# One graph-attention edge phase: three stages in a row, or one stage that does all three

### What does this kernel compute?

```python
logits = jnp.sum(q[dst] * k_j, axis=-1) / np.sqrt(C)        # k_j = k[src] + e, v_j = v[src] + e
m = jax.ops.segment_max(logits, dst, num_segments=n)
ex = jnp.exp(logits - m[dst])
denom = jax.ops.segment_sum(ex, dst, num_segments=n)
alpha = ex / denom[dst]
agg = jax.ops.segment_sum(alpha[..., None] * v_j, dst, num_segments=n)
```

### Which lines change?

`edges_2` takes the place of `edges_2a`, `segment_max` and `edges_2b`. A group's k, v, scores, maxima, exponentials, messages, sums and quotients are made in one pipeline of 15 steps; v stays in on-chip memory, in a ring of 12. Segment maxima inside a group come from a forward and a backward scan of 512 elements, for four groups at a time (4 x 8 = 32 lanes); masks of the segment borders are prepared in the ranking stage near the kernel's start and stored 8 times each. A running maximum goes from group to group; the carried sum is scaled by the exponential of a difference of maxima. The one-hot columns for the sums are made on ScalarE as Relu(1 - |column - rank|) instead of by VectorE's comparison. `e` and `q_p` have one buffer each in PSUM instead of two, the sums have one set instead of two. The matmuls of the sums and the spreading of q are the same in number and shape.

```diff
-        v_edge = dram("v_edge", [groups, P, GE])
-        logit_t, max_t = dram("logit_t", [tiles, H2, P]), dram("max_t", [tiles, H2, P])
...
+        reset_tab, open_tab = dram("reset_tab", [groups, H2, GE]), dram("open_tab", [groups, H2, GE])
...
+                            chain(dve.memset(reset_s[:], 0.0))
+                            chain(dve.tensor_tensor(reset_s[:, 1:], open_s[:, 1:], open_s[:, :-1], ALU.not_equal))
+                            chain(dve.tensor_scalar(reset_s[:], reset_s[:], LOW, None, ALU.mult))
+                            dve.tensor_scalar(open_s[:], open_s[:], 0.0, NEVER, ALU.is_gt, ALU.mult).then_inc(masked, 1)
...
+                            for table, mask in ((reset_tab, reset_s), (open_tab, open_s)):
+                                for h in range(H2):
+                                    sp.dma_start(table[:, h, :], mask[:]).then_inc(mask_out, 16)
+                            sp.wait_ge(mask_out, 2 * H2 * 16)
...
-        def edges_2a():
...
+        def edges_2():
...
+                e, q_p = ps("e", [P, G, D]), ps("q_p", [P, G, D])
+                sums = [ps(f"sums{m}", [P, HALF, width]) for m in range(2)]
...
+                        def load_masks(i, k):
+                            n = place(i, k)
...
+                                sp.wait_ge(topped, m - 1)
...
+                        rotation(sp, groups, (0, lambda i, k: load_window(sp, i, k, q_spread)), (0, load_masks), (SUM + 4, store), loop=False)
...
+                        def add_e(i, k):
...
+                            dve.tensor_tensor(key_e[k % 2][:], kv[k][:, :, 0:D], e[:], ALU.add).then_inc(k_done, 1)
...
+                                dve.wait_ge(weighed, n - DEEP + 1)
...
+                            dve.tensor_tensor(v_e[n % DEEP][:], kv[k][:, :, D:2 * D], e[:], ALU.add).then_inc(v_done, 1)
...
+                        def scan(m, count):
...
+                            dve.tensor_tensor_scan(best[b][0:lanes, :], reset[b][0:lanes, :], turn[0:lanes, :], LOW, ALU.add,
+                                                   ALU.max).then_inc(scanned, 1)
+                            dve.wait_ge(scanned, m + 1)
+                            back = best[b][0:lanes, 0:GE - 1][:, ::-1]
+                            dve.tensor_tensor_scan(back, reset[b][0:lanes, 1:GE][:, ::-1], back, best[b][0:lanes, GE - 1:GE],
+                                                   ALU.add, ALU.max).then_inc(swept, 1)
...
+                        def go_on(m, count):
...
+                            for g in range(count):
+                                n = m * QUAD + g
+                                nxt = run[b][:, g + 1, :] if g + 1 < QUAD else run[(m + 1) % 2][:, 0, :]
+                                if n:
+                                    dve.wait_ge(row_step, done + g if g else done - ROWS)
+                                dve.scalar_tensor_tensor(nxt, run[b][:, g, :], goes_on[:, n:n + 1], last[:, g, :], ALU.add,
...
+                            dve.tensor_tensor(came[b][:, 0:count, :], run[b][:, 0:count, :],
+                                              comes_in[:, some].unsqueeze(2).to_broadcast([1, count, H2]), ALU.add).then_inc(row_step, 1)
...
+                            dve.tensor_tensor(apart[b][:, 0:count, :], came[b][:, 0:count, :], first, ALU.max).then_inc(row_step, 1)
...
+                        def top(m, count):
...
+                            dve.tensor_copy(lift[b][0:lanes, :], lift_p[0:lanes, :]).then_inc(lifted, 1)
...
+                            dve.scalar_tensor_tensor(best[b][0:lanes, :], opened[b][0:lanes, :], lift[b][0:lanes, :], best[b][0:lanes, :],
+                                                     ALU.add, ALU.max).then_inc(topped, 1)
...
+                        def differ(m, count):
...
+                            dve.tensor_tensor(diff[m % 2][:, :, 0:count, :], scores[m % 3][:, :, 0:count, :],
...
+                        def weigh(i, k):
...
+                            dve.tensor_tensor(for_heads[:, :, :, 0:C2], v_e[n % DEEP][:].rearrange(by_head, c=C2),
...
+                        def ease_carry(i, k):
...
+                            dve.tensor_tensor(eased[k % 2][:].rearrange("p (h c) -> p h c", c=WIDE), carry_p.rearrange("p (h c) -> p h c", c=WIDE),
...
+                        def divide(i, k):
...
+                        rotation(dve, groups, (2, add_e), (2, score), (1, lambda i, k: mark_line(dve, i, k, q_spread)),
+                                 (6, each_quad(differ)), (5, each_quad(top)), (4, each_quad(go_on)), (3, each_quad(scan)),
+                                 (SUM, weigh), (SUM + 1, ease_carry), (SUM + 3, divide), loop=False)
...
+                        def part(i, k):
...
+                            for j in range(G):
+                                act.activation(away[:, first_at(j):first_at(j + 1)], columns[:, 0:(j + 1) * P], ACT.Abs,
+                                               bias=less_edge[:, n * G + j:n * G + j + 1]).then_inc(measured, 1)
...
+                        def mark(i, k):
...
+                            act.activation(hot[k % 2][:], away[:], ACT.Relu, bias=all_ones[:, 0:1], scale=-1.0).then_inc(marked, 1)
...
+                        def empty(i, k):
...
+                                act.wait_ge(joined, n)
...
+                            for a in range(2):
+                                last = act.copy(rows[k % 2][:, a * HALF:(a + 1) * HALF, :], sums[a][:])
...
+                        rotation(act, groups, (0, load), (SUM + 2, empty), (0, lambda i, k: copy_line(act, i, k)), (SUM, rise),
+                                 (5, each_quad(ease_off)), (SUM, part), (SUM, mark), loop=False)
...
+                                pe.wait_ge(v_done, n)
...
+                                pe.wait_ge(prod_done, n)
...
+                        def turn_logits(m, count):
...
+                            for j in range(G):
+                                last = pe.transpose(turn[0:count * H2, j * P:(j + 1) * P],
+                                                    scores[m % 3][:, j, 0:count, :].rearrange("p g h -> p (g h)"), ident[:])
...
+                        def turn_ends(m, count):
...
+                            for s, at in enumerate((0, GE - 1)):
+                                last = pe.transpose(ends[:, s * 32:s * 32 + lanes], best[m % 2][0:lanes, at:at + 1], ident[0:lanes, 0:lanes])
...
+                        def spread_lift(m, count):
...
+                            pe.matmul(lift_p[0:count * H2, :], came[m % 2][:, 0:count, :].rearrange("p g h -> p (g h)"),
...
+                        def turn_back(m, count):
...
+                            for j in range(G):
+                                last = pe.transpose(peak[:, j * QUAD * H2:j * QUAD * H2 + lanes], best[m % 2][0:lanes, j * P:(j + 1) * P],
+                                                    ident[0:lanes, 0:lanes])
...
+                        def draw(i, k):
...
+                            pe.wait_ge(evacuated, n)
...
+                            for t in range(G):
+                                last = pe.matmul(carry_p, carried[:, n, t:t + 1], rows[(k - 1) % 2][:, t, :], start=(t == 0), stop=(t == G - 1))
...
+                        def total(i, k):
...
+                                pe.wait_ge(evacuated, n)
...
+                        def join(i, k):
...
+                            pe.wait_ge(carry_eased, n)
+                            pe.matmul(sums[0][0:1, 0, :], all_ones[0:1, 0:1], eased[k % 2][:], start=False, stop=True,
...
+                        rotation(pe, groups, (SUM + 2, join), (0, lambda i, k: spread_line(pe, i, k)), (6, each_quad(turn_back)),
+                                 (5, each_quad(spread_lift)), (4, each_quad(turn_ends)), (3, each_quad(turn_logits)),
+                                 (SUM + 1, draw), (SUM + 1, total), (1, edge), (1, spread_q), loop=False)
...
-        edges_2a()
-        segment_max()
-        edges_2b()
+        edges_2()
```

More of the change, by code:

```diff
@@ L38 @@
 LOW = -3e38
+NEVER = -1e38
+QUAD = 4
 ROOT_BITS = 1626823135.0
@@ L402, in gnn @@
         zeros = sb0("zeros", [P, 8 * (D + H2)])
-        opens, local_edge = sb0("opens", [P, tiles]), sb0("local_edge", [P, tiles])
+        opens, local_edge, less_edge = (sb0(n, [P, tiles]) for n in ("opens", "local_edge", "less_edge"))
+        comes_in, goes_on = sb0("comes_in", [1, groups]), sb0("goes_on", [1, groups])
         closing = sb0("closing", [P, groups])
@@ L658, in rank_rows @@
                 line_s = sb("line_s", [groups, 2, GE], BF16)
+                reset_s, open_s = sb("reset_s", [groups, GE]), sb("open_s", [groups, GE])
                 own_p, whole_p = ps("own_p", [P, 512]), ps("whole_p", [P, 512])
@@ L1687, in nodes_1 @@
                 free()
-        def edges_2a():
-            wide = 2 * G * H2
+        def edges_2():
+            quads = -(-groups // QUAD)
+            WIDE = C2 + 1
+            width = H2 * WIDE
+            HALF = G // 2
+            DEEP, SUM = 12, 10
```

(93 more changed lines are left out.)

415 lines of the change are left out of this document (169 added, 246 removed).

### What did one profiled run look like?

The page is one execution under the profiler, slowest core; times in us unless marked ns, Lnnn a source line. Parts: engine busy times, 40 slices in busy tenths (PEclk is TensorE's granted clock), DMA queues, the critical chain, the costliest instruction groups (busy, mean ns, idle before and its releaser), DMA issues. The chain is left out here.

```text
span 6360.1 us, 108062 instructions
## 1 busy us (share of the span) xinstructions
PE 4997.9 (79%) x28275; PEld 3577.6 (56%) x28275; DVE 4453.5 (70%) x15688; ACT 2393.7 (38%) x6375; POOL 4380.5 (69%) x4005
## 2 busy tenths in 40 slices
PE   6887999799856664766678842997989896888888
PEld 4665787555555553322257742884555454666666
DVE  5665888433455556999957745886776665888798
ACT  0111666322112113444411100226877775333445
POOL 5773777677688886888877740005777776777798
PEclk8998999899988787889887966998999998999999
DMA  4665777455466667988867862544555663444576
GB/s 143 211 205 159 219 207 204 139 156 156 142 107 104 109 107 160 274 264 261 254 195 230 240 147 50 147 144 113 138 126 126 126 126 83 106 105 105 155 189 179
DMA packets 1468195, 1019.33 MB, mean 160 GB/s; under 512 B 167328, under 2 KB 1345650, under 8 KB 1467476
## 3 DMA queue, kind: packets, MB, share of 16 engines
q1 hardware_dynamic: 1282276, 737.37, 40.8%
q0 software_dynamic: 163072, 210.16, 17.9%
q10 hardware_dynamic: 22240, 64.90, 2.8%
HBM read 512.60 MB, written 522.48 MB: 163 GB/s over the span
## 5 line engine op out<-in xcount | busy, mean ns | idle before, releaser
L432 POOL DMA_INDIRECT l_nodes_ag<-agg,l_nodes_at x392 | 399.7, 1020 | 710.7 <-ACT l_nodes_at L426 589.3
L1532 POOL DMA_INDIRECT agg<-l_edges_b_rows,l_edges_b_at x392 | 607.1, 1549 | 134.0 <-issue 79.4
L1685 PE MATMUL l_nodes_y<-w_qkvs,l_nodes_x_t 128*128 128x512 f32 x784 | 443.6, 719 | 219.4 <-DVE l_nodes_qkvs L1622 218.7
L534 POOL DMA_INDIRECT to_col<-l_nodes_col_s,l_nodes_rank_at x392 | 411.6, 1050 | 225.7 <-issue 121.6
L2401 POOL DMA_INDIRECT l_edges_proj<-proj_tab,l_edges_src_s x392 | 402.9, 1028 | 130.5 <-issue 117.8
L534 POOL DMA_INDIRECT tgt_tab<-l_nodes_ext,l_nodes_rank_at x392 | 394.3, 1006 | 130.1 <-issue 118.9
L496 DVE TENSOR_SCALAR l_edges_a_at_rank<-l_edges_a_keys,own_rank 128x512 f32<-128x512 f32 (+3 forms) x784 | 262.8, 396 | 305.6 <-PE l_edges_a_h L1314 297.2
L534 POOL DMA_INDIRECT q_tab<-l_nodes_qkvs,l_nodes_rank_at x392 | 398.1, 1016 | 108.7 <-issue 103.8
L1290 POOL DMA_INDIRECT l_edges_a_at_row<-to_row,l_edges_a_row_i x392 | 380.2, 970 | 130.9 <-issue 109.4
L1771 POOL DMA_INDIRECT l_edges_a_kv<-kv_tab,l_edges_a_src_s x392 | 377.6, 963 | 134.4 <-issue 107.2
L932 POOL DMA_INDIRECT l_edges_fetched<-in_x,l_edges_index x392 | 387.1, 987 | 120.4 <-issue 109.4
(11 more groups left out here) (332 smaller groups left out, 14082.5 us busy)
## 6 DMA issues: line engine op xcount, KB each, us to landing
agg<-zeros ACTq DMA_DIRECT2D x98, 516.0 KB
l_nodes_xg<-x SPq DMA_DIRECT2D x196, 256.0 KB
kv_tab<-l_nodes_qkvs SPq DMA_DIRECT2D x98, 512.0 KB
agg<-l_edges_rows SPq DMA_DIRECT2D x98, 266.0 KB
l_nodes_ag<-agg SPq DMA_DIRECT2D x98, 266.0 KB
proj_tab<-l_nodes_ext SPq DMA_DIRECT2D x98, 264.0 KB
l_nodes_ag<-agg SPq DMA_DIRECT2D x98, 258.0 KB
l_nodes_ag_odd<-agg SPq DMA_DIRECT2D x98, 258.0 KB
```

The costliest lines, as they stand in the source:

```text
L432: pool.indirect_dma_start(ag[k][:, j, :], None, table, bass.IndirectOffsetOnAxis(at[k][:, j:j + 1].bitcast(U32), 0),).then_inc(a_in[k][j], 16)
L534: pool.indirect_dma_start(table, bass.IndirectOffsetOnAxis(at[k][:, j:j + 1].bitcast(U32), 0), rows[:, j, :], None, bounds_check=nodes - 1 ...
L1532: pool.indirect_dma_start(agg1[j // 2], bass.IndirectOffsetOnAxis(at[k][:, j:j + 1].bitcast(U32), 0), rows[k][:, j, :], None, compute_op=A ...
L1685: pe.matmul(y[j][:], x2_t[k][:, j, :], w_qkvs[:], start=True, stop=True).then_inc(y_done, 1)
```

### How long did it take before?

| | before |
|---|---|
| median of 3 runs | 6354.39 us |
| the profiled execution | 6362.04 us |
| its span in the profile | 6360.1 us |
| first gather of k and v issued (`edges_2a`) | 3240.8 us |
| first messages weighed (`edges_2b`) | 3934.0 us |
| last messages weighed | 4293.2 us |
| TensorE, VectorE, ScalarE, GpSimd busy over the span | 79%, 70%, 38%, 69% |

### What was expected?

TensorE was taken to bound the joined stage: about 890 us of work plus 50 of waits, about 940 us, 125 less than before. With 30 us for masks, 6354 - 125 + 30 gave about 6260 us, range 6185 to 6360.

### What happened to the run time?

New time over old: 0.9682, so faster.

The kernel with the joined stage took 6147.47 us (median of 8 runs, 6141.03 to 6159.94) against 6350.42 us before (median of 8, 6343.35 to 6354.41): a ratio of 0.9682, 95% interval 0.9672 to 0.9693, or 203 us less. The profiled execution's span is 6149.6 us, 210.5 us under the 6360.1 us of before.

A forecast was written before the change was run, and what follows sets the result against it.

The forecast's parts named there:

- The three stages take 1065 us together, the first at the pace of GpSimd's gathers, 5.0 us a group: Old stages, about 3240 to 4305 us: no overlap, 1065 us; GpSimd's gathers pace the first, 98 groups at about 5.0 us.
- TensorE is the limit of the joined stage, VectorE and ScalarE stay off the path: Joined stage: TensorE 9.1 us a group, VectorE an estimated 7.3, ScalarE near 5.1, both inside TensorE's time.
- TensorE's work is 890 us: Joined stage: 440 + 385 us, less about 40 for old transposes, plus 27 for joining matmuls, plus about 75 for small operations.
- TensorE waits 50 us for ScalarE to empty the single set of sums: Joined stage, after each group's join: about 0.5 us of TensorE waiting for ScalarE, 50 us in all.
- The masks near the start cost 30 us: Near the kernel's start: sixteen mask stores, 3.2 MB, and small operations before them lie open and add about 30 us.
- A round of 11 us, in which the engines wait for each other in turn: Joined stage: 11 us an iteration instead of 9.6, 1080 us, kernel about 6400 us; slower by over 0.2% had chance 0.13.

### Why was the prediction right in direction and wrong in size?

The prediction gave 6260 us (6185 to 6360) and faster with a chance of 0.80. It was faster, 6147.5 us against 6350.4, and by 203 us instead of 94; the time lies below the range.

**The main cause of the measured outcome** is that the middle stage, the segment maxima over all edges at once, had been serial time with TensorE idle, and is gone: with that stage alone left out of the kernel before (its last stage then read the logits in place of the maxima), it took 6164.6 us in one run against 6355.5 us, 191 us less where the whole change gave 203. From the first gather to the last quotient that kernel took 880 us, the kernel before 1059 and the joined one 846.5: 179 of the 213 us gained there. TensorE was busy for 0.4 us of the 185 us from 3745 to 3930 us in the kernel before. The joined stage does the scans on 32 lanes beside TensorE's work, and its length of 846.5 us is close to TensorE's own 798 us.

Step by step:

- *The three stages take 1065 us together, the first at the pace of GpSimd's gathers, 5.0 us a group.* Right: 1059 us from the first gather to the last quotient, and the 392 gathers started from 3240.8 to 3740.0 us, 5.1 us a group of four. In the joined stage GpSimd is no longer the limit: it waited 280 us for buffers of k and v to come free.
- *TensorE is the limit of the joined stage, VectorE and ScalarE stay off the path.* Right. TensorE was busy 673 of 695 us in the even part, 3325 to 4020 us; the pace was 8.24 us a group. At it VectorE's 512 of 600 us from 3400 to 4000 us are 7.0 us a group where 7.3 was estimated, and ScalarE's 325 are 4.5 where 5.1 was. When the edge term's matmuls were doubled, the kernel took 6218.4 us, and 0.89 of the 0.91 us added to TensorE in each group showed in the pace. With the one-hot columns back on VectorE the kernel took 6170.1 us, with VectorE busy for 668 of 695 us and at the limit itself: in the joined kernel it stands just under TensorE.
- *TensorE's work is 890 us.* This is the step that failed. The windows of the joined stage (74, 695 and 80 us) add up to 57.4 + 673.0 + 68.0 = 798 us, 92 us less. Four parts of it can be named. First, q, the edge term and the line were taken at their cost in the old first stage, where the granted clock was 0.88; in the joined stage, where it was 0.73 for the first 74 us and 1.00 from there on, they went from 284.2, 122.2 and 41.4 us to 259.5, 114.1 and 38.2 us, 36 us less. For q the clock shows in the single instructions: shortest, median and longest are the same before and after, 274, 275 and about 580 ns, while the mean fell from 308 to 291 ns, so fewer of them were long. Second, the last stage was entered as the sum of its rows, 385 us; its window from 3933 to 4300 us shows TensorE busy for 364 us, because groups of instructions that follow each other overlap in such rows: 21 us less. Third, the small transposes and matmuls for four groups were priced at about 0.27 us each, the length of one alone; four behind each other cost 0.15 us each or less (15.3 us for a hundred), and all of them 15.3 + 9.5 + 5.4 + 5.4 = 36 us instead of 75. Fourth, the joining matmul was 37.6 us instead of 27, in the other direction. 890 - 36 - 21 - 39 + 11 = 805 us, against 798 measured; the parts are read from rows that overlap somewhat, so they are rough. (The prediction's own terms add up to 887 us.)
- *TensorE waits 50 us for ScalarE to empty the single set of sums.* The total was right, 849 - 798 = 51 us over the three windows, its make-up only in part, so the total is partly luck: 29.9 us of it is this wait, 0.3 us a group instead of 0.5; another 11.3 us are gaps ahead of the q product for which the profile shows no cause, nearly all in the first 74 us, and the rest lies at the two ends of the stage.
- *The masks near the start cost 30 us.* Too much: the weights' first load moved by 14.6 us, and the stage began 10.9 us later. With the 92 us of TensorE's work, these 19 us make up 111 of the 113 us by which 6260 was too high.
- *A round of 11 us, in which the engines wait for each other in turn,* was the way to the slower side. The pace was 8.24 us a group. The single buffers of `e` and `q_p` did not hold TensorE: in each round it has the carry and the sums to do while VectorE reads them.

With the measured lengths the sum comes out: 6350.4 - 1059.4 + 846.5 + 10.9 = 6148 us, against 6147 measured.

What came with the joining beside this is small. Sending v to DRAM and back again cost 19 us by the median (6166.1 us; 9 and 28 us in two pairs of runs), with the transfers' share rising from 0.51 to 0.69. The joined stage is 34 us shorter than what was left of the stages once the middle one was out. TensorE was busy for 795 us in that kernel's stages and for 798 us in the joined one, so these 34 us are idle time: beside the gathers it had been busy for 428 of 504 us, and in the joined stage it has the sums and the carry to do there. Within the equal busy time the higher clock and the added small matmuls about cancel; how many of the 34 us would be there without the higher clock, no run shows.

One way to a slower ScalarE was open before the run: Exp, Abs and Relu in turn in every group, with a load of function tables between them. The trace shows none of it: the whole stage has one such load, of 1.3 us, and in one round Exp (L2004) started at 3604.14 us and took 0.28, and the four Abs (L1978) began at 3604.27. The Trainium skill, "ScalarE: Activation LUTs", section "Table sets: the hidden batching unit", states that cheap functions such as relu and abs are in every set, beside exp too; by that rule no reload falls between them, and the trace agrees.

### What carries over to other kernels?

Look first for stretches in which the engine that sets the pace elsewhere is idle: a serial stage between two full ones is worth nearly its whole length, here 179 of 185 us, if its work can be spread over the rounds of its neighbours on an engine that has room. When two stages are joined, take the pacing engine's time from windows (the union of its busy time), not from the sum of rows, and at the clock of the fuller stage, as the joined one will be full. Then keep the distance of the second engine in view: here VectorE had 1.2 us of 8.24 left, and giving it back 1.3 us of one-hot columns in each group cost 23 us in all.

### What did the runs show of the hardware?

- In these stages the granted clock was higher where TensorE was fuller: 0.88 with TensorE busy for 439 of 504 us, 0.99 with 364 of 367, 1.00 with 673 of 695, which is the upper level of 2.4 GHz, and 0.50, the lower level, from 3745 to 3930 us of the kernel before with TensorE nearly idle. The q product's instructions (L506 before, L504 after) had a mean of 308 ns in the stage at 0.88 and 291 ns in the joined one; at the upper level one took 275 ns, and the twenty of a group together 2.50 us. Before, then after (duration ns min/median/max, first and last start):

```profile
L506 PE MATMUL l_edges_a_q_p<-l_edges_a_ag,l_edges_a_at_rank x1960: 274/275/581, 3246.9 to 3742.1; 128*128 128x128 f32 x196
L504 PE MATMUL l_edges_q_p<-l_edges_ag,l_edges_at_rank x1960: 274/275/580, 3259.4 to 4047.4; 128*128 128x128 f32 x196
```

- The length of one matmul says little of what it costs in a row: 275 ns for one, 2.50 us for twenty, which is 125 ns each. The Trainium skill, "Perfetto Trace Analysis", section "Tensor Engine Instruction (MATMUL, LD_WEIGHTS)", states that the end of such an instruction is an estimate and no measurement; section "Identifying the Most-Contended Engine" states that the busy share of matmuls is not a good measure of how close TensorE is to the roofline. How the end of an instruction comes about no run here shows; that twenty of 275 ns take 2.50 us fits the first. The second is about the roofline; for the pace, doubling the edge term is the test here: 0.89 of 0.91 us a group showed, so in this stage a busy share of 97% did mean that TensorE had next to no room.
- VectorE and TensorE can both be nearly full at once: with the one-hot columns on VectorE they were busy for 668 and 656 of 695 us, and the pace was 8.48 us a group against 8.24.
